# Three order lists of finer pieces in place of one common list, in the main loop of a graph layer with mixture of experts

**Profile.** How to read it: one execution, slowest core, us unless ns; L and a number is a source line. 1 busy time by engine, 2 the same in 40 slices (tenths; PEclk the granted TensorE clock), 3 DMA queues, 4 the chain that set the end, 5 groups by cost and what they waited for, 6 DMA issues and landing times.

```text
span 1337.1 us, 26883 instructions
## 1 busy us (share of the span) xinstructions
PE 1166.2 (87%) x8398; PEld 1024.6 (77%) x8398; DVE 971.0 (73%) x3368; ACT 698.1 (52%) x1445; POOL 869.6 (65%) x932
## 2 busy tenths in 40 slices
PE   0089995979989998999999999998999989999997
PEld 0067774768878888788888887887888878888887
DVE  7866565768768777777787678775877777678763
ACT  2765562545554556365654464545555645564562
POOL 3367773777777777765777777777567777777000
PEclk9999997989989999899998999998999998999997
DMA  8575642443443444333444444444234443443100
GB/s 256 180 257 167 206 134 75 128 131 114 137 139 111 129 137 139 111 115 96 139 129 123 129 134 130 119 129 136 81 110 137 139 129 114 135 138 114 32 13 12
DMA packets 110047, 170.00 MB, mean 127 GB/s; under 512 B 31481, under 2 KB 81399, under 8 KB 109942
## 3 DMA queue, kind: packets, MB, share of 16 engines
q0 software_dynamic: 42400, 115.71, 29.3%
q10 hardware_dynamic: 32240, 30.37, 7.2%
q1 hardware_dynamic: 35302, 22.70, 5.6%
HBM read 149.51 MB, written 19.20 MB: 126 GB/s over the span
## 4 chain that ended last, share of the span: by engine, by line
PE 46%; POOL 19%; DVE 15%; issue 12%; ACT 4%; DMA 3%; SPq 0%; ACTq 0%; DVEq 0%; POOLq 0%
POOL ring L672 19%; PE bank L1004 15%; PE bank L991 13%; PE bank L925 8%; PE bank L958 4%; DVE onehot L1342 3%; PE bank L1017 2%; DVE area L1454 1%; PE bank L968 1%; DMA ring<-table_scratch,idx_stage 1%; PE bank L1117 1%; ACT wkv L824 1%; DMA lx<-in_x 1%; ACT bank L818 1%; DVE wkv L1413 1%
## 5 line engine op out<-in xcount | busy, mean ns | idle before, releaser
L672 POOL DMA_INDIRECT ring<-table_scratch,idx_stage x882 | 845.7, 959 | 344.3 <-issue 285.8
L1004 PE MATMUL bank<-we,wkv 128*128 128x256 f32 (+1 forms) x2352 | 341.1, 296 | 11.8 <-DVE wkv L1413 9.9
L1004 PEld LDWEIGHTS bank<-we,wkv 128*128 128x128 f32 (+1 forms) x2352 | 308.0, 195 | 28.7 <-issue 14.8
L991 PE MATMUL bank<-tokT,we 128*128 128x256 f32 (+1 forms) x2400 | 324.1, 287 | 0.0
L991 PEld LDWEIGHTS bank<-tokT,we 128*128 128x128 f32 x2400 | 302.9, 194 | 0.0
L925 PE MATMUL bank<-ring,onehot 128*128 128x512 f16 x882 | 221.0, 390 | 28.6 <-DMA ring<-table_scratch,idx_stage 22.1
L1413 DVE TENSOR_TENSOR wkv<-bank,wkv 128x512 fp32r<-128x512 f32 (+1 forms) x200 | 135.1, 675 | 137.7 <-ACT wkv L824 137.0
L818 ACT ACTIVATE bank<-bank,be 128x256 f32<-128x256 f32 (+1 forms) x400 | 160.3, 439 | 74.9 <-PE bank L991 71.7
L1454 DVE SCALAR_TENSOR_TENSOR area<-bank,comb,area 128x256 f32<-128x256 f32 (+1 forms) x392 | 168.8, 471 | 13.8 <-PE bank L1004 13.6
L925 PEld LDWEIGHTS bank<-ring,onehot 128*128 128x128 f16 x882 | 76.8, 99 | 111.6 <-issue 32.2
L1342 DVE TENSOR_SCALAR onehot<-iota_h,dst_rel 128x128 f16<-128x128 f16 x882 | 158.0, 276 | 3.2
(11 more groups left out here) (156 smaller groups left out, 1497.6 us busy)
## 6 DMA issues: line engine op xcount, KB each, us to landing
ring<-table_scratch,idx_stage POOLq DMA_INDIRECT x882
area<-xn_scratch ACTq DMA_DIRECT2D x48, 256.0 KB
table_scratch<-ring SPq DMA_DIRECT2D x12, 512.0 KB, 2.9
xn_scratch<-lx SPq DMA_DIRECT2D x6, 1024.0 KB, 5.8
area<-in_x ACTq DMA_DIRECT2D x24, 256.0 KB
out<-area ACTq DMA_DIRECT2D x24, 256.0 KB
lx<-in_x SPq DMA_DIRECT2D x5, 1024.0 KB, 13.7
stage_w<-in_we ACTq DMA_DIRECT2D x16, 256.0 KB, 3.1
```

Of the source, the lines that this page charges most:

```text
L672: pool.indirect_dma_start(out=ring[:, u, j, :].bitcast(F32), out_offset=None, in_=table_d.bitcast(F32), in_offset=bass.IndirectOffsetOnAxi ...
L991: last = pe.matmul(tokens(halves(bank_), s)[:, half], weight[:, wp, k, half * P:(half + 1) * P], tokens(act_parts[:, ap], s)[:, k], start= ...
L1004: last = pe.matmul(halves(bank_)[0:r, t, :], act_parts[:, ap, k, t * P:t * P + r], weight[:, wp, k, :], start=n == 0, stop=n == len(pairs) ...
```

**Starting point.**

| what | value |
|---|---|
| time, median of 3 runs (lowest to highest) | 1332.37 us (1326.67 to 1335.2) |
| time of the profiled execution | 1339.37 us |
| span of the profiled execution | 1337.1 us |
| mean granted TensorE clock (1 is full speed) | 0.966 |
| TensorE matmul busy | 1166.2 us (87%) |
| VectorE busy | 971.0 us (73%) |
| ScalarE busy | 698.1 us (52%) |
| GpSimd busy | 869.6 us (65%) |
| DMA | 170.00 MB, mean 127 GB/s |

**Computes.**

```python
xn = _layernorm(x, axis=-1)
# gnn:  agg = segment_sum(xn[src], dst);  h = (1 + eps) * xn + agg
#       relu(h @ W1 + b1) @ W2 + b2
# mix:  q, k = elu(xn @ wq + bq) + 1, elu(xn @ wk + bk) + 1;  v = xn @ wv + bv     (8 heads of 32)
#       kv = sum over nodes of k^T v;  k_sum = sum over nodes of k
#       ((q kv) / (q k_sum + 1e-6)) @ wo + bo
x = x + gnn + mix
# ffn:  tokens = layernorm(x); two of 8 experts by softmax of tokens @ router_w^T
#       tokens + sum over e of combine[:, e] * (gelu(tokens @ w1[e] + b1[e]) @ w2[e] + b2[e])
x = x + ffn
```

**Modification.** Each engine gets a list of its own, with other places for the entries. Entries that held several steps of one engine are cut: "trans" into "x_trans" and "h_trans", "gelu" of ScalarE into the activation and the copy "gelu_hi", "out" into one entry a tile, "ln2" of VectorE into "x_bias", "residual 0", "residual 1" and "scales", "toksplit" of VectorE into "tok_lo" and "acc", "weigh" of VectorE into "top" and "weigh". The instructions, their shapes, the buffers and the semaphores with their counts stay. The phases of four, three and two tiles of lead stay.

```diff
-        ORDER = ["trans", "split", "l1 0", "gelu 0", "hot soon 0", "combT", "combcopy", "q", "loadxa soon", "loadxn", "qexp", "l1 1",
-                 "gelu 1", "bias2", "store", "accbias", "gin1", "l2 0", "norm", "relu", "recip", "l1 2", "add 0",
-                 "gelu 2", "hot soon 1", "l1 3", "gelu 3", "l2 1", "spread", "l1 4", "add 1", "norm2", "qsplit",
-                 "gelu 4", "l2 2", "add 2", "hot soon 2", "agg soon 0", "out", "ln2", "agg soon 1", "l2 3", "add 3",
-                 "hot late 0", "agg soon 2", "l2 4", "h soon", "tok", "l1 5", "tokT", "gelu 5", "toksplit", "loadxa late", "add 4", "l1 6",
-                 "hot late 1", "hot late 2", "gelu 6", "agg late 0", "router", "weigh", "l2 5", "l1 7", "add 5", "agg late 1",
-                 "l2 6", "agg late 2", "gelu 7", "add 6", "h late", "l2 7", "add 7"]
+        PE_ORDER = ["x_trans", "l1 0", "l1 1", "q", "agg soon 0", "combT", "agg soon 1", "l1 2", "l2 0", "h_trans",
+                    "l1 3", "bias2", "norm", "gin1", "l2 1", "norm2", "agg soon 2", "l2 2", "l1 4", "out 0", "out 1",
+                    "l2 3", "l1 5", "agg late 0", "l2 4", "l1 6", "tok_trans", "l1 7", "l2 5", "router", "l2 6",
+                    "l2 7", "agg late 1", "agg late 2"]
+        ACT_ORDER = ["x_hi", "gelu 0", "loadxs", "gelu_hi 0", "gelu 1", "q_neg", "loadxa soon", "gelu_hi 1", "q_exp",
+                     "comb_hi", "store", "h_hi", "gelu 2", "gelu_hi 2", "spread", "relu", "loadxn", "relu_hi",
+                     "gelu 3", "q_hi", "gelu_hi 3", "gelu 4", "gelu_hi 4", "loadxa late", "gelu 5", "gelu_hi 5",
+                     "tok 0", "tok 1", "gelu 6", "tok_hi", "gelu_hi 6", "gelu 7", "gelu_hi 7", "top_exp"]
+        DVE_ORDER = ["x_lo", "hot soon 0", "hot soon 1", "hot soon 2", "gelu_lo 0", "gelu_lo 1", "hot late 0",
+                     "q_features", "comb_lo", "h_lo", "accbias", "x_bias", "recip", "hot late 1", "gelu_lo 2",
+                     "add 0", "add 1", "q_norm", "relu_lo", "q_lo", "gelu_lo 3", "add 2", "h soon", "residual 0",
+                     "gelu_lo 4", "residual 1", "scales", "gelu_lo 5", "add 3", "add 4", "hot late 2", "tok_lo",
+                     "gelu_lo 6", "add 5", "gelu_lo 7", "top", "acc", "add 6", "add 7", "weigh", "h late"]
         STAGE = {"a": ("loadxa", "hot", "agg", "h"), "p": ("loadxn",),
-                 "g": ("trans", "split", "q", "qexp", "gin1", "relu", "norm", "recip", "spread", "norm2", "qsplit",
-                       "out", "ln2", "tok", "tokT", "toksplit", "router", "weigh"),
-                 "m": ("combT", "combcopy", "bias2", "accbias", "l1", "gelu", "l2", "add", "store")}
+                 "m": ("combT", "comb_hi", "comb_lo", "bias2", "accbias", "l1", "gelu", "gelu_hi", "gelu_lo", "l2", "add", "store")}
         STAGE = {key: stage for stage, keys in STAGE.items() for key in keys}
...
-        def main_program(eng, stage_fn):
+        def main_program(eng, order, stage_fn):
 
             def step(n, u, tiles):
-                for name in ORDER:
+                for name in order:
                     key, *arg = name.split()
-                    if STAGE[key] == "a":
+                    if STAGE.get(key) == "a":
...
-                        ahead = AHEAD[STAGE[key]]
+                        ahead = AHEAD[STAGE.get(key, "g")]
...
+                elif key == "gelu_hi":
...
-                elif key == "trans":
+                elif key == "x_trans":
                     c_xn2.wait(pe, s, 16)
 
                     c_khi.wait(pe, s, 0)
                     c_klo.wait(pe, s, 0)
                     transposes(ps_g[0], xn2, s).then_inc(c_tx.sem, 1)
+                elif key == "h_trans":
...
-                elif key == "out":
+                elif key == "out" and i < tiles_of(s):
                     c_rhi.wait(pe, s, 1)
                     c_rlo.wait(pe, s, 1)
                     c_qhi.wait(pe, s, 1)
...
 
                     c_qf.wait(pe, s, 1)
                     c_r.wait(pe, s, 1)
-                    for t in range(tiles_of(s)):
-                        product(ps_out[t], [(rTs, wg2), (qTs, kvwo)], s, t).then_inc(c_o.sem, 1)
-                elif key == "tokT":
+                    product(ps_out[i], [(rTs, wg2), (qTs, kvwo)], s, i).then_inc(c_o.sem, 1)
...
-                elif key == "ln2":
+                elif key == "x_bias":
                     gchain.begin(s)
-                    inc, wait = gchain.inc, lambda: gchain.wait(dve)
                     c_xs.wait(dve, s, 16)
                     dve.tensor_tensor(cut(xs, s), cut(xs, s), bout[0:r, :].rearrange("p (o c) -> p o c", o=1).broadcast_to([r, nt, D]),
                                       ALU.add).then_inc(c_xb.sem, 1)
+                elif key == "residual" and i < nt:
                     c_xb.wait(dve, s, 1)
 
                     c_out.wait(dve, s, -16)
-                    for t in range(nt):
-                        c_o.wait(dve, s, t + 1)
-                        dve.tensor_tensor(acc[0:r, v, t, :], halves(ps_out[t])[0:r, t, :], xs[0:r, t, :], ALU.add).then_inc(c_x1.sem, 1)
-                        c_x1.wait(dve, s, t + 1)
-                        inc(dve.bn_stats(gstat[0:r, t, :], acc[0:r, v, t, :]))
+                    c_o.wait(dve, s, i + 1)
+                    dve.tensor_tensor(acc[0:r, v, i, :], halves(ps_out[i])[0:r, i, :], xs[0:r, i, :], ALU.add).then_inc(c_x1.sem, 1)
+                    c_x1.wait(dve, s, i + 1)
+                    gchain.inc(dve.bn_stats(gstat[0:r, i, :], acc[0:r, v, i, :]))
+                elif key == "scales":
...
+                elif key == "weigh":
+                    inc, wait = gchain.inc, lambda: gchain.wait(dve)
```

More of the change, by code:

```diff
@@ L828, in stage @@
                     act.dma_start(super_rows(out_d, s - 1), super_buf(acc[:, 1 - v], s - 1)).then_inc(c_out.sem, 16)
-                elif key == "combcopy":
+                elif key == "comb_hi":
                     c_ct.wait(act, s, 1)
@@ L832, in stage @@
                     act.activation(combT[:, 0:n], ps_l2[1][0:BR, 0:n], ACT.Copy).then_inc(c_ctc.sem, 1)
-                elif key == "split":
+                elif key == "loadxs":
                     c_x1.wait(act, s, 0)
                     act.dma_start(super_buf(xs, s), super_rows(x_d, s)).then_inc(c_xs.sem, 16)
+                elif key == "x_hi":
                     c_tx.wait(act, s, 1)
@@ L841, in stage @@
                                    scale=1.0 / TABLE_SCALE).then_inc(c_xhi.sem, 1)
+                elif key == "h_hi":
                     c_th.wait(act, s, 1)
@@ L845, in stage @@
                                    scale=1.0 / TABLE_SCALE).then_inc(c_hhi.sem, 1)
-                elif key == "qexp":
+                elif key == "q_neg":
                     c_q.wait(act, s, 1)
@@ L854, in stage @@
                     last.then_inc(c_qneg.sem, 1)
+                elif key == "q_exp":
                     c_qneg.wait(act, s, 1)
@@ L862, in stage @@
                     last.then_inc(c_r.sem, 1)
+                elif key == "relu_hi":
                     c_r.wait(act, s, 1)
@@ L872, in stage @@
                                        [r, nt * D // HD, HD]), ACT.Copy).then_inc(c_nx.sem, 1)
-                elif key == "qsplit":
+                elif key == "q_hi":
                     c_qs.wait(act, s, 1)
@@ L876, in stage @@
                     act.activation(tokens(qTs[:, 0], s), tokens(halves(ps_g[1]), s), ACT.Copy).then_inc(c_qhi.sem, 1)
-                elif key == "tok":
+                elif key == "tok" and i < tiles_of(s):
                     c_ln.wait(act, s, 1)
                     c_acc.wait(act, s, 0)
-                    for t in range(tiles_of(s)):
-                        act.activation(tok[0:rows(s), t, :], acc[0:rows(s), v, t, :], ACT.Identity,
-                                       bias=gnm[0:rows(s), t:t + 1], scale=gy[0:rows(s), t:t + 1]).then_inc(c_tok.sem, 1)
-                elif key == "toksplit":
+                    act.activation(tok[0:rows(s), i, :], acc[0:rows(s), v, i, :], ACT.Identity,
+                                   bias=gnm[0:rows(s), i:i + 1], scale=gy[0:rows(s), i:i + 1]).then_inc(c_tok.sem, 1)
+                elif key == "tok_hi":
                     c_tk.wait(act, s, 1)
@@ L888, in stage @@
                     act.activation(tokens(tokT[:, v, 0], s), tokens(halves(ps_g[0]), s), ACT.Copy).then_inc(c_khi.sem, 1)
-                elif key == "weigh":
+                elif key == "top_exp":
                     c_top.wait(act, s, 1)
@@ L906, in _ @@
             act.activation(kvwo[:, 0, :, :], halves(ps_g[1]), ACT.Copy).then_inc(s_kvz, 1)
-            main_program(act, stage)
+            main_program(act, ACT_ORDER, stage)
             last = STEPS - 1
@@ L1098, in stage @@
                     c_r.wait(pe, s, 1)
-                    for t in range(tiles_of(s)):
-                        product(ps_out[t], [(rTs, wg2), (qTs, kvwo)], s, t).then_inc(c_o.sem, 1)
-                elif key == "tokT":
```

(28 more changed lines are left out.)

**Forecast.** It took two streams of nearly the same length, TensorE's work and GpSimd's gathers, to bound the main loop: 1332 - 28 (TensorE's waits) + 4 (the end) = 1308 us, 8 times in 10 between 1286 and 1336 us.

**Effect.** The edit hardly moved the run time (-0.43%).

The changed kernel takes 1327.12 us (median of 8 runs, 1320.77 to 1328.79) against 1330.14 us before (8 runs, 1326.67 to 1336.9). The ratio estimated from all these runs is 0.9957, 95% interval 0.9936 to 0.9978 (the two medians alone give 0.9977): faster by 0.4%, within the 1% that counts as no change. The two profiled executions differ by more, 1325.0 against 1337.1 us of span, because the one of before was a long one (1339.37 us against its median of 1330.14). Their difference of 12.1 us is four times that of the medians, 3.0 us, so read it for where time went, not for how much.

What follows compares the result with a forecast made beforehand.

Steps and rivals of the forecast that it cites:

- The bounds: Main loop: TensorE busy 933.75 of 1000 us; GpSimd's 36 gathers make a turn at least 45.1 us, now 46.8 us.
- The failed step: Main loop: TensorE's waits for the low parts of combT (17.8 us) and gelu (9.9 us) go, minus 27.7 us.
- The gathers' waits: Main loop: TensorE's 22.1 us of waits for gathered rows are the gathers' pace and stay, perhaps up a little.
- The ring's pauses: Gathers wait 36.8 us for a free ring; most can go, the last gather starting at 1203 us at the earliest.
- The end: Behind the last gather: more work stands there than the 97 us before the change, estimated plus 4 us net.
- The way to the other side: Sums in a turn's first half catch gathers unlanded: TensorE's waits plus 22 us, end plus 10 us, 1336 us.

**Why the prediction was wrong.**

The main cause of the outcome: in the steady turns the gathers on GpSimd set the pace, in the old order already, so that the new order's saving on TensorE turned into waiting for gathered rows. With 12 instead of 18 gathers a tile in both kernels, and TensorE's work the same, the new order was worth 49 us (1304.69 to 1255.74 us); with all 18 it was worth 3 us (1330.14 to 1327.12 us). With 17 gathers a tile the changed kernel took 1272.04 us, 55 us less for one gather in eighteen.

- **The bounds.** The prediction saw two streams of nearly the same length and put a turn at no less than 45.1 us, by 36 gathers of 1.25 us. The trace shows that: 216 gathers in 271 us in a stretch of the old order, 180 in 225 us in one of the new.
- **The failed step.** It called TensorE's waits for the low parts of combT and gelu "minus 27.7 us, all on the path". The waits went, fully. But TensorE's wait for gathered rows rose from 22.1 to 40.1 us. Of the 27.7 us, 18.7 us lay in turns that took some 45 us because of the gathers, so they weren't on the path; the rest lay in the three turns at each drop of the lead (where the edge sums' lead over their turn shrinks by a tile) and behind the gathers. With 12 gathers a tile, so that none was awaited, most turns of the old order took 43.5 us, waits included: they were already shorter than 45.1 us. (The 11.0 us behind the low part of xT are for the most part not new: the kernel before has the same five waits, 7.8 us in all, with no producer named.) The prediction had taken the mean turn, 46.8 us, as the pace of all turns and read 1.7 us of room in each. The mean hides two kinds: turns at the gathers' pace, with no room, and the turns around a drop of the lead, where GpSimd stood still.
- **The gathers' waits "stay, perhaps up a little".** They rose by 18.0 us. They are the slack of the faster engine and take up whatever it saves.
- **The ring's pauses, of which "most can go".** From 240 us on they fell from 36.8 to 23.5 us only. 20.8 us of what is left are two pauses at the drops of the lead, where a turn sums one tile instead of two and so frees one half of the ring instead of both; the order before had them too (9.72 and 10.98 us). Of the other 16.1 us, 13.4 us went. The prediction didn't ask which pauses the order could reach.
- **The end.** It allowed 4 us more behind the last gather. In the profiled pair that part grew from 97.6 to 101.9 us, 4.3 us: right. With the first sums put back alone it was 98.2 us.
- **The way to the other side.** Sums in the first half of a turn were feared to double TensorE's waits for gathers. They nearly did (22.1 to 40.1 us), without harm: with the first sums put back to their old place the wait was 18.6 us and the time 1327.23 us, the same.
- **What the change did give.** In the profiled pair, 11.3 of the 12.1 us lie between the first drop of the lead and the end of the gathers. There the gathers' second pause at each drop, 6.43 and 6.38 us before, is gone. Over the whole execution their pauses fell by 16.7 us, the last gather started 16.4 us earlier, and 4.3 us more stood behind it: 12.1 us. How much of the 3 us between the medians comes of this no run shows.

The Trainium skill, Perfetto Trace Analysis, section Identifying the Most-Contended Engine, says to find the limit by the share of time in which an engine executes, and not to judge by the matmul share how near TensorE is to its roofline. In this trace the share of time by itself misleads: TensorE was busy 93% of the steady stretches and not the limit, GpSimd showed 76% (205.37 of 271 us) and was the limit, since 0.30 us of issue follows each gather of 0.95 us; by the measured rows, busy time plus issue is what counts. The same page, section DMA Instruction — SWDGE (GPSIMD), says that such a DMA's slice ends when its last descriptor is made and not when the data is there. The trace agrees as far as it records landings of such DMAs: of two row gathers at its start, with slices of 1.04 and 1.20 us, the data landed 5.8 to 5.9 us after the start. For the 882 gathers of the edge sums, with slices of 0.95 us, no landing is recorded.

**What to carry to other kernels.**

Before costing a change of order, find the stretches in which another engine's stream runs without a pause, and count its issue time as work: waits of TensorE in those stretches are slack, whatever they are named. A mean period over a loop with phases shows room that no single turn has; compare the period turn by turn, at a mark that stands in the same place of both orders. Where two streams lie within a few per cent, a run that thins out one of them tells in one step which is the limit and what the other would be worth alone.

**What the hardware showed that I had not expected.**

**A wait for gathers costs more than itself.** TensorE's timeline of the changed kernel:

```profile
298.98 2.50 PE L933 MATMUL bank<-ring,onehot 128*128 128x512 f16 x6 [4.07 <-DMA ring<-table_scratch,idx_stage]
301.27 0.63 PE L1053 MATMUL bank<-ident,comb 128*72 128x128 f32 x2
301.70 1.95 PE L933 MATMUL bank<-ring,onehot 128*128 128x512 f16 x6
```

and its windows there (the clock is the third from the end):

```profile
298.90:303.00 4.10, 4.02 (x12) 1.70 (x13) 0.80 (x2) 0.38 (x1) 3.00 (x4) 0.58 0.43 113
303.00:307.00 4.00, 4.00 (x34) 3.81 (x33) 0.00 (x0) 0.06 (x1) 2.96 (x4) 1.00 0.55 166
```

After 4.07 us idle the granted clock averages 0.58, mostly the lower level of 1.2 GHz, and the six sums take 2.50 us where six of them at 587.84 us, at 2.4 GHz, take 1.47 us. The Trainium skill, TensorE: Matmul & The Clock Gate, section HAM oscillation, describes this as work after a DMA wait that starts at the lower clock; the trace agrees (0.58 behind 4.07 us). A slower clock also makes busy time of the same work: in the stretch of six turns TensorE was busy 251.70 us for 1897 matmuls at a mean clock of 0.98 before, and 255.64 us for 1904 at 0.96 after, 1.2% more each. Over the whole loop this doesn't show (933.75 us for 6985 and 937.98 us for 7062, both at 0.97). No loss of time from it shows here: the turns of that stretch took 45.7 us, and their 36 gathers 36 x 1.261 = 45.4 us.

**Some turns start late.** With 12 gathers, five of the changed kernel's turns waited for the low part of xT. The timeline of one:

```profile
1037.88 0.69 DVE L1478 SCALAR_TENSOR_TENSOR xT<-bank,xT 128x512 fp32r<-128x512 f32 x1 [3.24 <-issue]
...
1038.81 2.83 PE L1000 MATMUL bank<-xT,wq 128*128 128x256 f32 x12 [2.77 <-DVE xT L1478]
```

VectorE stood 3.24 us before the first instruction of its list, with nothing awaited that the trace shows. These turns took 44.5 to 45.6 us where the others took 40.7 us. The change didn't bring this: the kernel before has five such starts in the same turns, there with TensorE's wait put to issue:

```profile
388.36 0.69 DVE L1469 SCALAR_TENSOR_TENSOR xT<-bank,xT 128x512 fp32r<-128x512 f32 x1 [2.61 <-issue]
...
389.15 1.66 PE L991 MATMUL bank<-xT,wq 128*128 128x256 f32 x12 [1.81 <-issue]
```

Their number is that of the loops' jumps back (three loops of 3, 3 and 2 rounds: 2 + 2 + 1), which points at the jump; no run isolated it. The Trainium skill, Runtime: NRT & Kernel Launch, section Instruction fetch mechanics, says that a taken branch to code outside the loaded window stalls for its fetch, which would fit. With 18 gathers the changed kernel has the same five waits, 11.0 us in all, in turns that the gathers pace.
